# The half-level shortcut products in other places and with other columns, the pad rows shared by two engines, the squares in halves

### What does this kernel compute?

```python
def basic_block(x, w1, w2, stride=1, ds=None):
    out = relu(conv3(x, w1, stride) * BN_S)
    out = conv3(out, w2, 1) * BN_S
    identity = conv1x1(x, ds, stride) * BN_S if ds is not None else x
    return relu(out + identity)

def _L0_conv_ref(x, ...):
    x = basic_block(x, e0b0c1, e0b0c2)
    x = basic_block(x, e0b1c1, e0b1c2)
    f0 = x
    x = basic_block(x, e1b0c1, e1b0c2, stride=2, ds=e1b0ds)      # half level
    x = basic_block(x, e1b1c1, e1b1c2)
    f1 = x
    x = basic_block(x, e2b0c1, e2b0c2, stride=2, ds=e2b0ds)      # quarter level
    x = basic_block(x, e2b1c1, e2b1c2)
    x = (relu(deconv2(x, dec0w) * BN_S) + f1) * BN_S
    return (relu(deconv2(x, dec1w) * BN_S) + f0) * BN_S

x = x + _L0_conv_ref(_gn(x), ...)
x = x + deform_conv(_gn(x), conv2d(_gn(x), w_off, b_off), w_def)
```

### Which lines change?

The shortcut products of the half level read every second column and give all the columns of two rows at a time, so a step's products go to the unused second half of its four banks as sums of their own. Step 0's are placed ahead of the first inner products, and step 1's after the first two rounds of V2 and V3 of step 0. VectorE adds them to the copied inner product, split by odd and even columns (`add_shortcut`, four instructions per step), and makes minus and plus from that. Of the pad rows from the map `hx1` on, GpSimd copies those that come from the HI half (in the unswapped inner pads one of two rows), ScalarE the others; readers wait for both. GpSimd's scaling of the deconvolution weights stands before its pads. The squares of a deconvolution tile are taken in two instructions, one for each row parity, each waiting for the two results that it reads. The core of the diff:

```diff
 MAPS = ["x0", "s1", "x2", "s3", "x4", "ht1", "hx1", "ht2", "hx2", "qt1", "qx1", "qt2"]
+SHARED_PADS = MAPS[MAPS.index("hx1"):]
+POOL_OUTER_AT, POOL_INNER_AT = ({name: 2 * n + 1 + k for n, name in enumerate(SHARED_PADS)} for k in range(2))
 OUTER_AT, INNER_AT = ({name: 2 * n + 1 + k for n, name in enumerate(MAPS)} for k in range(2))
...
                 bank_free(at + 1)
-            def padded(count):
-                pe.wait_ge(pads, count)
+            def padded(name, inner):
+                pe.wait_ge(pads, (INNER_AT if inner else OUTER_AT)[name])
+                if name in SHARED_PADS:
+                    pe.wait_ge(pool_pads, (POOL_INNER_AT if inner else POOL_OUTER_AT)[name])
                 settled(pe)
             def tap(layer, level, at, region, half, ky, kx, rows, start, stop):
...
                     pe.wait_ge(half_u_made, i + 1)
-                if n == 0:
-                    pe.wait_ge(odd_taken, STEPS_OF)
-                    pe.wait_ge(even_taken, STEPS_OF)
-                elif n == 1:
-                    emptied("e1b0c1", 4)
-                else:
+                if n >= 2:
                     pe.wait_ge(half_odd_taken, n - 1)
...
                 half_rounds(n, V3, at + 2, range(K - 1), True, False)
+                if n == 0:
+                    shortcut_products(1)
                 half_rounds(n, V2, at, [K - 1], False, False).then_inc(half_m2_made, 1)
                 half_rounds(n, V3, at + 2, [K - 1], False, False).then_inc(half_m3_made, 1)
...
-                c, at = n % HALF.steps, 4 * ((n + 1) % 2)
+                at = 4 * ((n + 1) % 2)
+                if n == 0:
+                    pe.wait_ge(odd_taken, STEPS_OF)
+                    pe.wait_ge(even_taken, STEPS_OF)
+                    settled(pe)
+                else:
+                    emptied("e1b0c1", 4)
                 for region in (B, A):
-                    for odd, banks in ((1, at), (0, at + 2)):
+                    for piece in range(2):
                         for half in (LO, HI):
-                            first = 1 + 2 * HALF.starts(c)[region] + (1 if half is HI else 0)
-                            rows = X[half, region, first:first + 2 * HALF.step - 1:2, 1 + 2 * odd:2 * HALF.side:4]
-                            mm = pe.matmul(by_rows(psum[half, banks + region, 0:HALF_TILE], HALF.side // 2), wdss[half, 0, :], rows,
-                                           start=False, stop=False, skip_group_check=True)
+                            first = 1 + 2 * (HALF.starts(n)[region] + HALF.step // 2 * piece) + (1 if half is HI else 0)
+                            rows = X[half, region, first:first + HALF.step - 1:2, 1:2 * HALF.side:2]
+                            to = psum[half, at + region + 2 * piece, HALF_TILE:2 * HALF_TILE]
+                            mm = pe.matmul(by_rows(to, HALF.side), wdss[half, 0, :], rows, start=True, stop=True, skip_group_check=True)
                     if region == B:
                         mm.then_inc(shortcut_done, 1)
+                mm.then_inc(half_short_made, 1)
                 pe.wait_ge(shortcut_done, n + 1)
                 settled(pe)
             def half_outer_products(n):
                 at = 4 * ((n + 1) % 2)
-                if n < HALF.steps:
-                    pe.wait_ge(half_minus_made, n + 1)
-                    pe.wait_ge(half_plus_made, n + 1)
-                    settled(pe)
-                    shortcut_products(n)
                 for v, first, seed, made in ((V4, 0, half_minus_made, half_odd_made), (V1, 2, half_plus_made, half_even_made)):
...
                 settled(pe)
             halving("e1b0c1", X, HALF, "x4", x_ready)
+            pe.wait_ge(half_u_made, 1)
+            shortcut_products(0)
             for i in range(len(HALF_CONVS)):
...
                 act.activation(both(X, FULL, c, 1, W0), of, IDENT, bias=gn[:, 10:11], scale=gn[:, 9:10]).then_inc(normed, 1)
-            def outer_pads(t, level):
+            def outer_pads(t, level, halves=(LO, HI)):
                 cols = slice(1, 1 + level.side)
-                for half in (LO, HI):
+                for half in halves:
                     act.activation(t[other(half), A, 0, cols], t[half, A, 1, cols], ACT.Copy, scale=masks[half, EDGE:EDGE + 1])
...
                 ins.then_inc(pads, 1)
-            def inner_pads(t, level, swapped):
+            def inner_pads(t, level, swapped, halves=(LO, HI)):
                 cols = slice(1, 1 + level.side)
                 if swapped:
-                    for half in (LO, HI):
+                    for half in halves:
                         act.activation(t[other(half), B, 0, cols], t[half, A, level.rows, cols], ACT.Copy, scale=masks[half, INNER:INNER + 1])
...
                 else:
-                    act.activation(t[:, B, 0, cols], t[:, A, level.rows, cols], ACT.Copy, scale=masks[:, INNER:INNER + 1])
-                    ins = act.activation(t[:, A, level.rows + 1, cols], t[:, B, 1, cols], ACT.Copy, scale=masks[:, INNER:INNER + 1])
+                    ins = act.activation(t[:, B, 0, cols], t[:, A, level.rows, cols], ACT.Copy, scale=masks[:, INNER:INNER + 1])
+                    if len(halves) == 2:
+                        ins = act.activation(t[:, A, level.rows + 1, cols], t[:, B, 1, cols], ACT.Copy, scale=masks[:, INNER:INNER + 1])
                 ins.then_inc(pads, 1)
             def copy_m2(n):
...
                     settled(act)
+                    halves = (LO, HI) if layer == "e1b0c1" else (LO,)
                     if c == 0:
-                        outer_pads(dst, level)
+                        outer_pads(dst, level, halves)
                     if c == level.steps - 1:
-                        inner_pads(dst, level, swapped)
+                        inner_pads(dst, level, swapped, halves)
             def half_copy_m2(n):
...
                     if c == 0:
-                        outer_pads(HX, HALF)
+                        outer_pads(HX, HALF, (LO,))
                     else:
-                        inner_pads(HX, HALF, False)
+                        inner_pads(HX, HALF, False, (LO,))
             def square(n):
-                act.wait_ge(final_rows, n + 1)
                 half = FULL.rows // 2
-                rows = X[:, n // 2, 1 + half * (n % 2):1 + half * (n % 2 + 1), 1:1 + W0]
-                act.activation(squared[:, n], rows, ACT.Square, bias=shift[:, 0:1],
-                               accum_out=squares[:, n:n + 1]).then_inc(squared_rows, 1)
+                for par in range(2):
+                    act.wait_ge(dve_tiles, DVE_AT["dec1"] + 4 * n + 2 * par + 2)
+                    first = 1 + half * (n % 2) + par
+                    rows = X[:, n // 2, first:first + half - 1:2, 1:1 + W0]
+                    act.activation(squared[:, n, half // 2 * par:half // 2 * (par + 1)], rows, ACT.Square, bias=shift[:, 0:1],
+                                   accum_out=squares[:, 2 * n + par:2 * n + par + 1]).then_inc(squared_rows, 1)
             def root(n):
...
                 half_combined(m, half_outer, HALF.side, 1, 0, 2, ALU.subtract).then_inc(half_terms[0], 1)
+            def add_shortcut(n):
+
+                dve.wait_ge(half_short_made, n + 1)
+                if n:
+                    dve.wait_ge(half_plus_made, n)
+                    settled(dve)
+                for odd in range(2):
+                    for region in (A, B):
+                        part = lambda t: t.rearrange("p (k r x) -> p k r x", k=2, x=HALF.side // 2)
+                        first = psum[:, 4 * ((n + 1) % 2) + region, HALF_TILE + odd:HALF_TILE + odd + 1]
+                        of = view(first, (2 * BANK, 2), (HALF.side, HALF.step // 2), (2, HALF.side // 2))
+                        ins = dve.tensor_tensor(part(half_short[:, odd, region]), of, part(half_mid[:, n % 2, region]), ALU.add)
+                ins.then_inc(half_short_added, 1)
+                dve.wait_ge(half_short_added, n + 1)
+
             def half_minus_plus(n):
...
                 dve.wait_ge(half_m3_made, n + 1)
-                mid_ = half_mid[:, n % 2]
-                dve.tensor_tensor(half_odd_banks(n), mid_, half_even_banks(n), ALU.subtract).then_inc(half_minus_made, 1)
-                dve.tensor_tensor(half_even_banks(n), mid_, half_even_banks(n), ALU.add).then_inc(half_plus_made, 1)
+                to_odd = to_even = half_mid[:, n % 2]
+                if n < HALF.steps:
+                    add_shortcut(n)
+                    to_odd, to_even = half_short[:, 1], half_short[:, 0]
+                dve.tensor_tensor(half_odd_banks(n), to_odd, half_even_banks(n), ALU.subtract).then_inc(half_minus_made, 1)
+                dve.tensor_tensor(half_even_banks(n), to_even, half_even_banks(n), ALU.add).then_inc(half_plus_made, 1)
             def half_add_relu(n):
...
             def add_raw():
-                dve.wait_ge(half_even_made, HALF.steps)
+                dve.wait_ge(half_short_made, HALF.steps)
                 settled(dve)
...
```

(83 more changed lines are left out.)

### What does the profiler show before the change?

One profiled execution on the slowest core, in us unless ns is written; L12 is line 12 of the kernel. 1 busy time (PEld: TensorE's weight loads), 2 busy tenths in 40 slices (PEclk: granted clock), 3 DMA queues, 4 the chain that ended last, 5 costly groups with the idle time before them and its releaser, 6 DMA issues.

```text
span 429.9 us, 12324 instructions; the slowest of 8 cores (422.9 to 429.9 us)
## 1 busy us (share of the span) xinstructions
PE 379.2 (88%) x5410; PEld 216.1 (50%) x5410; DVE 286.7 (67%) x399; ACT 169.4 (39%) x259; POOL 37.6 (9%) x52
## 2 busy tenths in 40 slices
PE   0469999999999999999989988978999768988894
PEld 0344333333333333333446566664478646877693
DVE  0869997579889766665133458987769576665531
ACT  1044433424224334331421352340658657666540
POOL 1300000000000000000960001000048000000000
PEclk9999999999999999999998999899999989999998
DMA  7720001111110010008600000000032100001012
GB/s 203 236 74 2 28 29 29 29 29 30 27 29 8 27 38 2 0 2 244 213 7 2 2 2 3 3 2 2 0 71 67 54 2 3 3 5 24 3 29 58
DMA packets 14416, 17.40 MB, mean 40 GB/s; under 512 B 9882, under 2 KB 11386, under 8 KB 13464
## 3 DMA queue, kind: packets, MB, share of 16 engines
q1 hardware_dynamic: 13912, 15.35, 12.7%
q10 hardware_dynamic: 448, 1.21, 1.1%
HBM read 13.99 MB, written 1.49 MB: 36 GB/s over the span
## 4 chain that ended last, share of the span: by engine, by line
PE 83%; DVE 5%; issue 5%; DMA 3%; ACT 3%; SPq 0%; DVEq 0%; ACTq 0%
PE psum L833 40%; PE psum L882 8%; PE psum L971 7%; PE psum L1036 4%; PE psum L1265 4%; PE psum L1095 4%; PE psum L1338 4%; DMA x_raw<-x 3%; PE psum L1206 3%; PE psum L1054 2%; PE psum L1087 2%; PE psum L1005 2%; DVE hat L2110 1%; PE psum L1201 1%; ACT dist_x L1654 1%
## 5 line engine op out<-in xcount | busy, mean ns | idle before, releaser
L833 PE MATMUL psum<-v_terms,u 64*64 64x512 f32 x768 | 87.1, 599 | 2.6 <-issue 2.6
L833 PE MATMUL psum<-outer_terms,u 64*64 64x512 f32 x768 | 89.4, 608 | 0.0
L833 PEld LDWEIGHTS psum<-v_terms,u 64*64 64x64 f32 x768 | 30.5, 134 | 56.2 <-issue 56.2
L833 PEld LDWEIGHTS psum<-outer_terms,u 64*64 64x64 f32 x768 | 29.8, 131 | 56.2 <-issue 56.2
L1482 ACT ACTIVATE xm<-xm 128x2048 f32<-128x2048 f32 x8 | 15.4, 1919 | 55.9 <-DVE xm L1841 55.9
L1476 ACT ACTIVATE sm<-psum 128x1024 f32<-128x1024 f32 x16 | 18.1, 1130 | 45.3 <-PE psum L833 45.3
L1095 PE MATMUL psum<-zeros 128*128 128x256 f32 x80 | 20.6, 415 | 16.6 <-DMA x_raw<-x 16.6
L1841 DVE TENSOR_TENSOR xm<-psum,xm 128x1024 f32<-128x1024 f32 x16 | 19.6, 1226 | 17.3 <-PE psum L833 17.3
L2101 DVE TENSOR_SCALAR dist_x<-dist_x 128x512 f32<-128x512 f32 x36 | 15.3, 425 | 23.2 <-ACT dist_x L1654 23.0
L1811 DVE TENSOR_TENSOR v_terms<-sm 128x1152 f32<-128x1152 f32 (+1 forms) x16 | 20.0, 1285 | 12.8 <-issue 9.7
L1265 PE MATMUL psum<-hat,win 64*64 64x144 f32 x512 | 25.7, 319 | 1.9 <-DVE outt L2137 1.1
(11 more groups left out here) (198 smaller groups left out, 580.5 us busy)
## 6 DMA issues: line engine op xcount, KB each, us to landing
raw<-x SPq DMA_DIRECT2D x4, 1024.0 KB, 12.0
x_raw<-x SPq DMA_DIRECT2D x3, 1024.0 KB, 12.1
w3s<-w SPq DMA_DIRECT2D x8, 288.0 KB, 2.8
x_raw<-x SPq DMA_DIRECT2D x2, 512.0 KB, 15.9
x1t<-xm SPq DMA_DIRECT2D x16, 64.0 KB, 2.2
out<-outt SPq DMA_DIRECT2D x14, 64.0 KB, 2.2
later_w4s<-w ACTq DMA_DIRECT2D x1, 864.0 KB, 5.8
offd<-offp SPq DMA_DIRECT2D x8, 54.0 KB
```

The lines of the kernel that those rows point to most:

```text
L833: mm = pe.matmul(by_rows(to, PAIR_W), u4[half, i, v, K - 1 - j if mirrored else j, :], of[half, region, row:row + CHUNK, cols], start=star ...
```

### What were the times without the change?

| what | value |
|---|---|
| time before, median of 3 runs | 432.02 us (431.47 to 433.25) |
| the profiled execution: its own time | 431.67 us |
| the profiled execution: span of its slowest core (core 7) | 429.9 us (cores: 422.9 to 429.9 us) |
| granted TensorE clock, by core | 0.981 to 0.994 |
| busy share of the span, core 7: PE, DVE, ACT, POOL | 88%, 67%, 39%, 9% |
| half-level shortcut products, PE L1005 | 32 records, 215 to 243 us is the stage around them |

### Faster or slower?

The edit saved 1.0% of the run time.

The changed kernel takes 427.61 us (median, 427.10 to 428.14), the kernel before 432.63 us in the same comparison. The ratio is 0.990, with a 95% interval of 0.987 to 0.993: about 5 us faster.

What follows compares the result with a forecast made beforehand. TensorE, nearly always busy through the half level and in the chain of waits, was taken as the bound. Savings of 7.0 - 1.3 + 0.3 = 6.0 us, taken as 5.7, gave 426.3 us, between 424.0 and 429.0 us.

Steps and rivals of the forecast that it cites:

- the shortcut products' access to SBUF: Half level: shortcut records cost 0.24 us on columns four apart, 0.14 us two apart; 32 records save about 3.4 us.
- The filled wait: Half level: the 1.86 us in which TensorE waits for half_v are filled by work moved from behind, 1.9 us.
- the new waits: Half level: VectorE's four extra additions per step give TensorE two waits of 0.4 to 0.8 us, 1.3 us given back.
- the prediction's terms for it without the clock: Half level: columns 3.4 us and filled wait 1.9 us saved, new waits 1.3 us given back, pads 0.3 us saved.
- The clock: Half level, 5.4 us behind the half_v wait: granted clock stays at 1.00 instead of 0.68, worth 1.7 us.
- The step that failed: Quarter level: the pads, two of four serial 0.35 us copies now on GpSimd, lie under the middle-row products.
- a gain of 0.3 us: Later half-level steps: sharing pad copies with GpSimd shortens the two waits by perhaps 0.3 us in all.
- The squares: Deconvolutions: splitting the squares gains almost nothing, because the 20 zero products end at 314.47 us whatever ScalarE does.

### Why was the prediction right in total and wrong in one step?

The prediction was 426.3 us within 424.0 to 429.0 us; the time is 427.61 us, 5.0 us less than before where 5.7 us less were forecast. The range held, but one step failed outright, and a clock effect that the prediction did not see made up for half of it in the balance. That part is luck.

**The main cause of the 5 us is the shortcut products' access to SBUF.** They were said to cost 0.24 us a record on columns four apart and 0.14 us on columns two apart, 3.4 us over 32 records (these two figures make 3.2 us). In the changed kernel a record lasts 0.390 us, and 0.631 us with only the columns put back to four apart; records overlap and two quadrants work side by side, so that kernel's half level is 3.6 us longer, and it takes 432.3 and 433.1 us, the time of before. The length of the rows is not the cause: in the kernel before, products of eight rows of 32 columns take 0.630 us on columns four apart and 0.392 us on columns two apart. The note on SBUF "cachelines" in the Trainium skill, page "SBUF — State Buffer", section "Door 1: The DMA port swizzle", says that lines are 16 bytes and that full bandwidth needs at least two accesses to each. Fp32 columns two apart make two per line, columns four apart make one; the two durations agree with it. They do not prove it, as only these two steps were run. The note goes on to name 4 fp32 as how far one can stride for free; if that means a step of four, the 0.631 us is against it.

**The filled wait and the new waits.** TensorE's idle 1.86 us ahead of the second group of inner products was to be filled, and 1.3 us given back to VectorE's additions. The idle time is gone, and the trace shows new waits of 0.20, 0.57 and 0.16 us, 0.9 us in all. With the shortcut products at their new places but on columns four apart, the half level is 0.8 us shorter than before. Together with the columns, and 0.1 us of the pads, it shrank from 47.0 to 42.6 us on a core with an undisturbed clock: 4.4 us, where the prediction's terms for it without the clock make 3.4 + 1.9 - 1.3 + 0.3 = 4.3 us. Each of these terms came out within 0.4 us of its forecast.

**The clock.** The prediction expected 1.7 us back from the granted clock of 0.68 behind the 1.86 us wait. That low clock was real on the slowest core before, but only on 2 of the 8 cores (the half level's first convolution took 21.6 us there against 19.9 us on the others). It is gone after. What the prediction did not see: before, the clock also fell behind the 2.0 us wait for the last rows of the half level, ahead of the first products of the quarter level, on 7 of 8 cores (0.72 from 269 to 275 us on the slowest). These products then took 5.8 us instead of 4.2 us. After the change the wait is still 2.0 us long and the clock stays at 1.00 on all 8 cores. With all pads on ScalarE that is worth 1.5 us. With shared pads it is worth nothing: the late pad stops the same products for as long. Where the clock fell all the same, on two cores of the kernel with columns four apart, the quarter level took as long as on the other six. With the shortcut part alone the clock stays on all 8 as well. Why it stays is not settled: with columns four apart it fell on 2 of 8 cores, with the raw input added in pieces on 2, with it left out on 1.

**The step that failed: "in the quarter level the pads lie under the middle-row products".** It held for ScalarE's copies and was assumed for GpSimd's. A GpSimd copy of 128x64 took 4.42 us in place of 0.44 us because VectorE was then adding the raw input to the map, both operands in SBUF, and TensorE waited 1.25, 0.86 and 0.26 us for pads. With all pads back on ScalarE the quarter level is 3.0 us shorter; with VectorE's addition left out and the pads still shared it is shorter by the same 3.0 us. So the change's pad part is a loss of about 3 us, not a gain of 0.3 us. The half level shows what it gave at best: 0.1 us (42.67 to 42.58 us).

This could have been seen in the trace of the kernel before: VectorE's four additions, 8.9 us together, start at 268.56 us there, and ScalarE copies the last pads of the half level's result from 268.76 us. The Trainium skill, "SBUF — State Buffer", section "Who interferes with whom", says that GpSimd's only ports are shared with VectorE, and that a VectorE instruction with two SBUF inputs contends with a GpSimd instruction that reads SBUF, while one with a single SBUF input outside its two-port modes does not. The traces agree: 4.42 us beside the additions, 0.44 us beside the statistics, which read one tensor. The Trainium skill's section also has the loser blocked for the whole of the other's instruction; here one copy was held for 4.0 us across some six instructions of 0.61 us, so for back-to-back instructions the measurement is worse than that.

**The squares.** They were said to be worth almost nothing because TensorE's 20 products of zeros last until after them. That held: 9.57 us from the first of those products to the offset convolution before and after, although the moments were ready about 1 us earlier.

The balance, from the slowest core of before to the slowest of after: 48.6 to 42.6 us in the half level (6.1 us won, 1.7 us of it the clock), then 1.5 us lost in the quarter level, 4.5 us in all. The loss is 1.5 us and not 3.0 us only because the kernel before had itself lost 1.5 us there to the lower clock. On the one core where it had not, the quarter level grew by the full 3.0 us. If all had been like that core, the change would have been worth about 3.5 us, an estimate (5.0 - 1.5), against the 5.7 us forecast. The measured 5.0 us also includes the scatter of the last 110 us. With the shortcut part alone the kernel took 424.8 to 426.0 us, about 7 us less than before and near the predicted figure, but by another sum: 6.0 us in the half level on the slowest core and the 1.5 us of clock in the quarter level that were not forecast.

### What carries over to other kernels?

Before small copies are moved to GpSimd because it idles, look at what VectorE runs at that moment: not how busy it is, but whether its instructions read two tensors from SBUF (a copy of 0.44 us took 4.42 us), or scale a map from SBUF to SBUF (a pair of 0.82 us took 1.35 us). When TensorE reads a strided fp32 operand, choose the layout of the products so that the step is two columns and not four, even if another engine has to sort the results; here that cost VectorE 2.8 us and saved TensorE 3.6 us. When an engine is slow behind a wait for two reasons at once, removing one of them gives nothing. And shortening work that ends under a fixed filler (the products of zeros) gives nothing until the filler is shortened too.

### What did the runs show of the hardware that was not expected?

A GpSimd copy of 64x32 elements, 0.36 us by itself, was held for 4.0 us behind a row of VectorE instructions of 0.61 us each, although there were several ends of instructions at which it could have gone. In the same kernel an earlier copy came through after 1.23 us, 0.3 us after the end of the second of them. TensorE's clock after a wait of 2.0 us fell to 0.72 on 7 of 8 cores in one kernel and on none in three others that have the same wait. These are one profiled execution each.
